# Two chained 2048 x 2048 layers in split fp32: each product of halves by seven sub-products in place of eight

**Profiler page.** One profiled execution on the slowest core, in us unless ns is written; L12 is line 12 of the kernel. 1 busy time (PEld: TensorE's weight loads), 2 busy tenths in 40 slices (PEclk: granted clock), 3 DMA queues, 4 the chain that ended last, 5 costly groups with the idle time before them and its releaser, 6 DMA issues.

```text
span 2888.0 us, 32659 instructions
## 1 busy us (share of the span) xinstructions
PE 2875.0 (100%) x12672; PEld 2379.8 (82%) x12672; DVE 888.0 (31%) x615; ACT 663.8 (23%) x480; POOL 334.8 (12%) x265
## 2 busy tenths in 40 slices
PE   8999999999999999999999999999999999999999
PEld 7888888888888888888888888888888888888887
DVE  4233332333223332233322333223322233223222
ACT  3222222222222222222222221222212222122211
POOL 1111101111111111111111111111111111111110
PEclk9999999999999999999999999999999999999999
DMA  5234332343322433224332243223442234322232
GB/s 181 98 118 146 134 108 93 117 145 134 109 99 110 147 133 109 105 103 157 125 107 105 104 159 132 104 97 113 150 141 103 91 124 139 142 102 91 102 124 79
DMA packets 67875, 345.29 MB, mean 120 GB/s; under 512 B 7444, under 2 KB 8596, under 8 KB 31636
## 3 DMA queue, kind: packets, MB, share of 16 engines
q1 hardware_dynamic: 49136, 311.45, 30.9%
q10 hardware_dynamic: 18724, 33.64, 3.2%
HBM read 311.50 MB, written 33.55 MB: 119 GB/s over the span
## 4 chain that ended last, share of the span: by engine, by line
PE 99%; DMA 0%; DVE 0%; ACT 0%; SPq 0%; POOL 0%; issue 0%
PE o_ps L571 16%; PE o_ps L570 16%; PE o_ps L569 16%; PE y_ps L543 16%; PE y_ps L545 16%; PE y_ps L544 16%; PE y_ps L552 1%; PE o_ps L497 1%; PE o_ps L498 1%; DMA w_in<-in_base_units 0%; DMA x_in<-in_x_units 0%; DVE w_lo L378 0%; ACT w_hi L262 0%; SPq L131 0%; SPq L135 0%; DVE o_st L444 0%
## 5 line engine op out<-in xcount | busy, mean ns | idle before, releaser
L378 DVE TENSOR_TENSOR w_lo<-w_in,w_hi 128x2048 fp32r<-128x2048 f32 x255 | 590.1, 2314 | 1540.3 <-ACT w_hi L262 1540.3
L262 ACT CAST w_hi<-w_in 128x2048 fp32r<-128x2048 f32 x255 | 486.9, 1910 | 1807.6 <-PE y_ps L545 772.9
L569 PE MATMUL o_ps<-w_hi,y_hi 128*128 128x512 f32 x2048 | 796.7, 389 | 0.0
L570 PE MATMUL o_ps<-w_lo,y_hi 128*128 128x512 f32 x2048 | 796.7, 389 | 0.0
L571 PE MATMUL o_ps<-w_hi,y_lo 128*128 128x512 f32 x2048 | 796.7, 389 | 0.0
L543 PE MATMUL y_ps<-x_hi,w_hi 128*128 128x512 f32 x2032 | 790.5, 389 | 1.0 <-DVE w_lo L378 1.0
L545 PE MATMUL y_ps<-x_hi,w_lo 128*128 128x512 f32 x2032 | 790.5, 389 | 0.0
L544 PE MATMUL y_ps<-x_lo,w_hi 128*128 128x512 f32 x2032 | 790.5, 389 | 0.0
L225 POOL TENSOR_TENSOR w_in<-w_in,strip 128x512 f32<-128x512 f32 x255 | 331.6, 1300 | 2509.0 <-DMA w_in<-in_base_units 1259.6
L570 PEld LDWEIGHTS o_ps<-w_lo,y_hi 128*128 128x128 f32 x2048 | 384.4, 188 | 79.9
L569 PEld LDWEIGHTS o_ps<-w_hi,y_hi 128*128 128x128 f32 x2048 | 384.4, 188 | 79.8
(11 more groups left out here) (28 smaller groups left out, 261.4 us busy)
## 6 DMA issues: line engine op xcount, KB each, us to landing
w_in<-in_weight_units SPq DMA_DIRECT2D x128, 1024.0 KB, 4.8
w_in<-in_base_units SPq DMA_DIRECT2D x127, 1024.0 KB, 4.8
out_y<-o_st ACTq DMA_DIRECT2D x128, 256.0 KB, 2.7
x_in<-in_x_units SPq DMA_DIRECT2D x28, 1024.0 KB, 6.5
b_in<-in_lora_b_rows SPq DMA_DIRECT2D x32, 256.0 KB
x_in<-in_x_units SPq DMA_DIRECT2D x16, 256.0 KB, 4.7
w_in<-in_base_units SPq DMA_DIRECT2D x4, 256.0 KB, 5.9
a_in<-in_lora_a_cols SPq DMA_DIRECT2D x8, 128.0 KB, 2.6
```

The source lines that it names most:

```text
L262: nc.scalar.copy(w_hi[g % 2][:, :, :].rearrange("p k o -> p (k o)"), w_in[g % 2][:, :]).then_inc(w_hi_done, 1)
L378: nc.vector.tensor_tensor(w_lo[g % 2][:, :, :].rearrange(flat), w_in[g % 2][:, :], w_hi[g % 2][:, :, :].rearrange(flat).bitcast(F32), ALU. ...
L569: nc.tensor.matmul(o_ps[m][:, :], y_hi[:, k, s], wh[:, r, :], start=(k == 0), stop=False)
L570: nc.tensor.matmul(o_ps[m][:, :], y_hi[:, k, s], wl[:, r, :], start=False, stop=False)
```

**Starting point.**

| what | value |
|---|---|
| time, median of 3 runs | 2890.3 us |
| span of the profiled execution | 2888.0 us |
| TensorE matmuls | 12672, busy 2875.0 us (100%) |
| VectorE | 615 instructions, busy 888.0 us (31%) |
| ScalarE | 480 instructions, busy 663.8 us (23%) |
| GpSimd | 265 instructions, busy 334.8 us (12%) |
| moved by DMA | 345.29 MB, mean 120 GB/s |
| chain that ended last | PE 99% |

**Computes.**

```python
x: (8, 512, 2048)          # all float32
A, Bw = lora_A_w[ids_lora], lora_B_w[ids_lora]        # (8, 16, 2048), (8, 2048, 16)
h = einsum('bsd,brd->bsr', x, A)
x = x + einsum('bsd,od->bso', x, base_weight) + base_bias + einsum('bsr,bor->bso', h, Bw)
w = weight[ids_weight]                                # (8, 2048, 2048)
x = x + einsum('bsi,boi->bso', x, w)
```

**Modification.** Both layers go by one level of Strassen's algorithm in Winograd's form: the operands are halved in each dimension, seven products of sums of the halves are made, and their results are added up. In layer 0 the two halves of the token dimension are two batches of a pair; in layer 1 they are the two halves of one batch. The order of the seven products is P1, P5, P6, P7, P3, P4, P2.

All of layer 0 is now made before layer 1, pair after pair. For a pair the small product h of both batches comes first (8 blocks of x, each split into its parts in a pair of buffers), then two groups (j) of seven products with two steps (kk) of 48 matmuls each. The parts of x are made anew for each step. The sums of the base weight are made once, on GpSimd, in four sets at the start, stored to DRAM and loaded in each later use. The results are summed in PSUM, and ScalarE and VectorE read the banks into four accumulators. GpSimd makes the sums of y; the seven leaves of y go to DRAM and are loaded again in layer 1. In layer 1 a product has four steps of 24 matmuls; VectorE makes three of the four weight sums, GpSimd the fourth, and the weights are split half a unit at a time. Loops become straight code. The diff, cut to its core:

```diff
+ST_P1, ST_P5, ST_P6, ST_P7, ST_P3, ST_P4, ST_P2 = range(7)
+NST = 7
...
-        x_hi = sb("x_hi", [P, KT, S], F32R)
-        x_lo = sb("x_lo", [P, KT, S], F32R)
-        y_hi = sb("y_hi", [P, KT, S], F32R)
-        y_lo = sb("y_lo", [P, KT, S], F32R)
+        raw = [sb(f"raw{i}", [P, UE], F32) for i in range(12)]
         w_hi = [sb(f"w_hi{i}", [P, UK, CW], F32R) for i in range(2)]
         w_lo = [sb(f"w_lo{i}", [P, UK, CW], F32R) for i in range(2)]
-        w_in = [sb(f"w_in{i}", [P, UE], F32) for i in range(2)]
-        x_in = sb("x_in", [P, UE], F32)
-        a_in = sb("a_in", [P, KT, RANK], F32)
-        a_cols = sb("a_cols", [P, KT, REP, 2 * RANK], F32R)
-        b_in = sb("b_in", [P, CW], F32)
-        b_rows = sb("b_rows", [P, CW], F32R)
-        h_rows = sb("h_rows", [P, S], F32R)
-        o_st = [sb(f"o_st{i}", [P, CW], F32) for i in range(2)]
+        x_hi = [sb(f"x_hi{i}", [P, UK, S], F32R) for i in range(2)]
+        x_lo = [sb(f"x_lo{i}", [P, UK, S], F32R) for i in range(2)]
+        c11 = sb("c11", [P, 4, CW], F32)
+        c12 = sb("c12", [P, 4, CW], F32)
+        c21 = sb("c21", [P, 4, CW], F32)
+        c22 = sb("c22", [P, 4, CW], F32)
+        small_in = sb("small_in", [P, HE], F32)
+        b_rows = [sb(f"b_rows{i}", [P, CW], F32R) for i in range(2)]
+        h_rows = [sb(f"h_rows{i}", [P, S], F32R) for i in range(2)]
...
+        s_sums = nc.dram_tensor("s_sums", (4, 2, 2, P, UE), F32)
+        y_leaves = nc.dram_tensor("y_leaves", (NB, NST, 2, P, HE), F32)
...
         @block.sync
...
+            def load_w0(p, j, st, kk):
+                n = step0(p, j, st, kk)
+                slot = W0_RAW[kk]
+                if n >= 2:
+                    q = n - 2
+                    sp.wait_ge(w0_lo_done, q + 2 * (q // (2 * RSTEPS)) + 3)
+                if st in S_STAGE:
+                    i = S_STAGE[st]
+                    if p == 0:
+                        sp.wait_ge(s_stored[S_SLOT[i]], 16 * (2 * j + kk + 1))
+                    src = s_sums[i, j, kk]
+                else:
+                    ho, hd = {ST_P1: (0, 0), ST_P4: (1, 1), ST_P2: (0, 1)}[st]
+                    src = base_units[2 * ho + j, 2 * hd + kk]
+                sp.dma_start(raw[slot][:, :], src).then_inc(raw_loaded[slot], 16)
...
+            def store_sums(q):
+                j, kk = divmod(q, 2)
+                for n, i in enumerate((0, 2, 1, 3)):
+                    sp.wait_ge(s_summed, 4 * q + n + 1)
+                    sp.dma_start(s_sums[i, j, kk], raw[SUM_RAW[S_SLOT[i]]][:, :]).then_inc(s_stored[S_SLOT[i]], 16)
...
+            load_x_h(0, 0)
+            for i in (1, 2, 0):
+                load_sum_in(0, i)
             sp.wait_ge(ids_loaded, 32)
+            load_a(0, 1)
+            load_x_h(0, 1)
+            load_sum_in(0, 3)
+            load_a(0, 0)
+            load_x_h(0, 2)
+            load_w0(0, 0, ST_P1, 0)
+            load_x_h(0, 3)
+            load_w0(0, 0, ST_P1, 1)
+            store_sums(0)
+            for i in (1, 2, 0, 3):
+                load_sum_in(1, i)
+            for p, j, st, kk in steps0():
+                n = step0(p, j, st, kk)
+                if n + 2 < 2 * NP * RSTEPS:
+                    m = n + 2
+                    load_w0(m // (2 * RSTEPS), m // RSTEPS % 2, m % RSTEPS // 2, kk)
+                if p == 0 and j == 0 and (st, kk) in ((ST_P1, 0), (ST_P5, 1), (ST_P7, 0)):
+                    q = 1 + ((ST_P1, 0), (ST_P5, 1), (ST_P7, 0)).index((st, kk))
+                    store_sums(q)
+                    if q < 3:
+                        for i in (1, 2, 0, 3):
+                            load_sum_in(q + 1, i)
...
+            load_y(0, 0)
+            load_y(0, 1)
+            store_y(p, 1, 0, True)
+            store_y(p, 1, 0, False)
+            for q in range(4):
+                for n in ((2, 3) if q == 0 else (4, 6) if q == 1 else ()):
+                    sp.wait_ge(y1_stored[n], 16 * 2 * NP)
+                for n in ((2, 3) if q == 2 else (4, 6) if q == 3 else ()):
+                    sp.wait_ge(y0_stored[n], 16 * 2 * NP)
+                load_w(0, 1, 1, q, None)
...
         @block.gpsimd
...
+            def make_sums(q, done):
+                a11, a21, a22, a12 = (raw[i][:, :] for i in SUM_RAW)
+                j, kk = divmod(q, 2)
+                pool.wait_ge(raw_loaded[SUM_RAW[2]], 16 * (q + 1))
+                if j == kk:
+                    add_identity(raw[SUM_RAW[2]], w0_plus_i)
+                    pool.wait_ge(w0_plus_i, done + 1)
+                pool.wait_ge(raw_loaded[SUM_RAW[1]], 16 * (q + 1))
+                nc.gpsimd.tensor_tensor(a22, a21, a22, ALU.add).then_inc(s_summed, 1)
+                pool.wait_ge(raw_loaded[SUM_RAW[0]], 16 * (q + 1))
+                if j == kk:
+                    add_identity(raw[SUM_RAW[0]], w0_plus_i)
+                    pool.wait_ge(w0_plus_i, done + 2)
+                nc.gpsimd.tensor_tensor(a21, a11, a21, ALU.subtract).then_inc(s_summed, 1)
+                pool.wait_ge(s_summed, 4 * q + 2)
+                nc.gpsimd.tensor_tensor(a11, a22, a11, ALU.subtract).then_inc(s_summed, 1)
+                pool.wait_ge(s_summed, 4 * q + 3)
+                pool.wait_ge(raw_loaded[SUM_RAW[3]], 16 * (q + 1))
+                nc.gpsimd.tensor_tensor(a12, a12, a11, ALU.subtract).then_inc(s_summed, 1)
...
+                nc.gpsimd.tensor_tensor(s3, a11, a21, ALU.subtract).then_inc(y_summed, 1)
+                nc.gpsimd.tensor_tensor(s1, a21, a22, ALU.add).then_inc(y_summed, 1)
+                pool.wait_ge(y_summed, y_sum_count(p, j, hs, 1))
+                nc.gpsimd.tensor_tensor(s2, s1, a11, ALU.subtract).then_inc(y_summed, 1)
+                pool.wait_ge(y_summed, y_sum_count(p, j, hs, 2))
+                nc.gpsimd.tensor_tensor(s4, a12, s2, ALU.subtract).then_inc(y_summed, 1)
...
+            def make_t3(b):
+                wa, wb, wc = w_roles(b)
+                for q in range(4):
+                    slot, n = w_load_count(b, 1, 1, q)
+                    pool.wait_ge(raw_loaded[slot], n)
+                    if q == 0:
+                        pool.wait_ge(w1_plus_i, 4 * b + 4)
+                    pool.wait_ge(t_done, 12 * b + q + 1)
+                    nc.gpsimd.tensor_tensor(raw[wb[q]][:, :], raw[wc[q]][:, :], raw[wb[q]][:, :], ALU.subtract
+                                            ).then_inc(t3_done, 1)
...
         @block.scalar
...
+            def split_x(p, q, src):
+                g = p * PX + q
+                if g >= 2:
+                    act.wait_ge(pe0, x_free(g - 2) + 1)
+                nc.scalar.copy(wide(x_hi[g % 2]), src).then_inc(x_hi_done, 1)
...
+                q = wq(p, j, st, kk)
+                act.wait_ge(pe0, w_free(q - 2) + 1)
+                nc.scalar.copy(wide(w_hi[q % 2]), raw[slot][:, :]).then_inc(w0_hi_done, 1)
...
+            def y_split(b, i):
+                n = 2 * NST * b + i
+                act.wait_ge(y_loaded, 16 * (n + 1))
+                if n >= 4:
+                    act.wait_ge(pe1, 2 * (2 * (n - 4) + 2))
+                else:
+                    act.wait_ge(pe0, EV0 - 2 + n // 2 + 1)
+                nc.scalar.copy(y_half(x_hi, n % 4), y_in[:, :]).then_inc(y_hi_done, 1)
...
         @block.vector
...
+            def sum_x(p, j, t, kk):
+                qa, qb, qc = (raw[x[kk]][:, :] for x in x_roles(p, j))
+                if t == 0:
+                    slot, n = x_load_count(p, j, 0, 1, kk)
+                    dve.wait_ge(raw_loaded[slot], n)
+                    nc.vector.tensor_tensor(qa, qb, qa, ALU.subtract).then_inc(x_summed, 1)
...
+            def add_u4(p, j):
+                n = 2 * p + j
+                for m in range(4):
+                    dve.wait_ge(a0_read, 4 * (4 * n + 1) + m + 1)
+                    nc.vector.tensor_tensor(c12[:, m, :], ps_b[:, m, :], c12[:, m, :], ALU.add).then_inc(u4_done, 1)
+            def read_b0(p, j, st):
+                n = 2 * p + j
+                i = {ST_P7: 0, ST_P3: 1, ST_P2: 2}[st]
+                to = (c22, c12, c11)[i]
+                ho = (1, 0, 0)[i]
+                for m in range(4):
+                    if st == ST_P7:
+                        dve.wait_ge(a0_read, 4 * (4 * n + 2) + m + 1)
+                    elif m < 3:
+                        dve.wait_ge(b0_summed, 3 * (2 * n + i - 1) + m + 1)
                     else:
+                        dve.wait_ge(pe0, ev(p, j, st, 1) + 1)
+                    k = (2 * ho + j) * 4 + m
+                    nc.vector.scalar_tensor_tensor(to[:, m, :], ps_b[:, m, :], bias[:, k:k + 1], to[:, m, :], ALU.add,
+                                                   ALU.add).then_inc(b0_read, 1)
+            def w1_split(b, st, q, h):
+                n = BSTEPS * b + 4 * st + q
+                wa, wb, wc = w_roles(b)
+                src = {ST_P7: wb, ST_P3: wc, ST_P2: wb}.get(st, wa)[q]
+                dve.wait_ge(w1_hi_done, 2 * n + h + 1)
+                if n < 2 and h == 0:
+                    dve.wait_ge(pe0, EV0 - 2 + n + 1)
```

(316 more changed lines are left out.)

848 lines of the change are left out of this document (492 added, 356 removed).

**Effect.** Slower: a run takes 1.2% more time than it did.

The changed kernel takes 2927.28 us (median of 4 runs, 2923.94 to 2927.7) against 2890.39 before: ratio 1.0125, 95% interval 1.0111 to 1.014. It is slower by 1.25%, although TensorE has 12% fewer matmuls. Lines of the page after: span, busy time, granted clock in 40 slices, chain by engine.

What follows compares the result with a forecast made beforehand. The prediction took TensorE to bound the kernel before; 2517 us of matmuls plus idle time (start 55, pairs 42, layer switch 18, layer 1 24, end 9) gave 2665 us, range 2605 to 2770.

Steps and rivals of the forecast that it cites:

- 11136 matmuls: Whole kernel: 10752 product matmuls and 384 small ones, of unchanged shape, take 2517 us; 347 us go from the chain.
- start: Before the first products: loading about 14 MB takes 49 us, only h (14 us) runs, second sum set late for P5; together 55 us.
- three pair boundaries: Layer 0, three later pairs: eight x blocks through two buffers, 3.0 us per block against 1.81, refill 14 us: 42 us.
- layer switch: Between the layers: third y leaf loaded behind the last y sums, their stores and four weights: 18 us.
- end: End of the kernel: 9 us of idle TensorE time, given without a working.
- about 3 us per batch is lost, 24 us: Layer 1: VectorE's work of 5.4 us, more with bank reads, against TensorE's 5.42 us step loses 24 us in all.
- three operations of 2.3 us fit into 10.85 us: Layer 0: three VectorE operations of 2.3 us fit into 10.85 us; no loss was added for this.
- The way to slower that was named: Layer 1: VectorE paces 224 steps at about 7.2 us, not 5.42; adds 399 us, near 3040 us; slower overall given 0.04.

**Why the prediction was wrong.**

The forecast was 2665 us; 2927.28 was measured. The main cause: GpSimd's new sums stop VectorE. VectorE's subtracts of two SBUF tensors and GpSimd's sums of two SBUF tensors do not run side by side; whichever comes second waits for the other's end (a half-unit subtract that takes 1.21 us alone took 5.54 beside a sum). With only the fourth weight sum of layer 1 moved from GpSimd to VectorE, all work kept, the kernel took 2807.3 us, 120 less. With all of GpSimd's sums cut to 8 columns, loads, stores and waits kept, it took 2735.4 us, 192 less; the 72 us between lie outside layer 1's batches, and there the runs do not part VectorE's stops from the time of the sums themselves. A second cause, a load issued too late, cost 68 us: with that load issued two steps earlier alone it took 2859.6 us. With both causes away (sums cut, load earlier) it took 2667.2 us.

The Trainium skill states this on its page "SBUF — State Buffer", section "Who interferes with whom": a VectorE instruction with two SBUF inputs contends with a GpSimd instruction that reads SBUF, and what they contend for is an exclusive lock. The trace agrees: two half-unit subtracts beside a GpSimd sum ended 2.22 us after it, about the time of two alone. In the trace of before 231 of 255 unit subtracts had no GpSimd work beside them and took 2.29 us. The other 24 took 2.53 us on average, the longest 3.24: the sign was there, hidden by the mean of 2.314.

Point by point; the measured terms are the time of a stretch above 0.2266 us for each of its matmuls, slow matmuls after a wait included. The start goes up to P7 of the first group, that group's P5 included.

| term | forecast, us | in the changed kernel, us | with both causes away, us |
|---|---|---|---|
| 11136 matmuls | 2517 | 2523 | 2523 |
| start | 55 | 69 | 45 |
| three pair boundaries | 42 | 60 | 42 |
| P5 in layer 0 | 0 | 42 | 24 |
| P3 in layer 0 | 0 | 70 | 2 |
| layer switch | 18 | 34 | 31 |
| layer 1 | 24 | 121 | 0 |
| end | 9 | 5 | 5 |

The columns add up to 2665, 2924 and 2672 us; the two profiled executions span 2925.9 and 2673.1 us.

- Right: the matmul count and the distance between two, 347 us taken from TensorE's work. The gain was made, and given back in waits.
- Wrong step, "about 3 us per batch is lost, 24 us" in layer 1: 15.2 us a batch. The sum of VectorE's work per step was sound (with the fourth sum added VectorE was busy for 127 of 152 us and TensorE waited for nothing), but GpSimd's four sums a batch, 5.4 us each, were taken to run beside it. Each stops it; TensorE then waits about 5 us, twice a batch, and makes its next matmuls 0.43 us apart.
- Wrong step, "three operations of 2.3 us fit into 10.85 us" in layer 0. They fit, but beside y's sums on GpSimd such an operation took 2.9 to 4.5 us, and beside the sums of the base weight up to 6.7. P5 lost 42 us and the pair boundaries 60. With both causes away P5 lost 24 and the boundaries 42. Stores of y that are issued late also hold up P5: ScalarE's bank reads, ahead of its copies for P5, waited 95.8 us in all for them in the changed kernel and still 81.9 with both causes away. How P5's 42 us divide is open.
- Missed: VectorE's in-order program. A sum for P4 that waits for a load stands ahead of the bank read that P3 waits for; about 9 us in each of eight groups.
- Mis-sized: the start, 69 us instead of 55, where a sum of the base weight took 5.9 to 6.2 us on average and 5.2 had been worked out; and the switch between the layers, 34 us instead of 18, a figure that was given without a working. No run took the switch apart.
- Left out: the clock. In the changed kernel 402 distances between matmuls are near 0.43 us instead of 0.2266, which adds 80 us; these are part of the terms above.
- The way to slower that was named, VectorE pacing layer 1 with its own work, is not what happened: more of that work made the kernel faster.

That the forecast lies 2 us from the time with both causes away is partly luck: layer 1 was put at 24 and lost nothing there, P5 at 0 and lost 24, the start at 55 and lost 45, the switch at 18 and lost 31.

**What to carry to other kernels.**

Before work goes to an idle GpSimd, see whether VectorE is at that moment making operations on two SBUF tensors; 32 such sums cost 120 us here. Look at the longest of a group, not its mean, and hold it against GpSimd's rows. Where each engine runs its program in order, follow what stands ahead of the operation that the bottleneck waits for, loads included. A wait of 6 us on TensorE cost about 9 here, since the matmuls after it ran at the lower clock.

**What the runs showed of the hardware.**

- VectorE and GpSimd took turns by whole instructions: beside VectorE's subtracts GpSimd's 128x1024 sum took 4.31 us instead of 2.46. Cut to 8 columns, the fourth weight sum took 1.11 us on average in layer 1, where VectorE is busiest, and the sums of y 0.20 to 0.26 us in layer 0 (means of their groups).
- VectorE's additions with one input in PSUM (128x512, 0.69 us) were no longer when a GpSimd sum ran beside them, in the four that did (0.68 to 0.69 us).
- ScalarE's copies were the same with and without a GpSimd sum beside them (1.05 us for 128x1024).
